# A graph network kernel: attention and router edges with a deeper look-ahead

**Trace summary.** How to read it: one execution, slowest core, us unless ns; L and a number is a source line. 1 busy time by engine, 2 the same in 40 slices (tenths; PEclk the granted TensorE clock), 3 DMA queues, 4 the chain that set the end, 5 groups by cost and what they waited for, 6 DMA issues and landing times. The chain is left out here.

```text
span 5680.6 us, 68008 instructions
## 1 busy us (share of the span) xinstructions
PE 4069.4 (72%) x17728; PEld 2577.8 (45%) x17730; DVE 3234.5 (57%) x10150; ACT 2202.9 (39%) x3971; POOL 2802.4 (49%) x2922
## 2 busy tenths in 40 slices
PE   6477779898889995667777776541666766666676
PEld 5433545555556664444444444340334443434343
DVE  7655355453544556677777776753555555555555
ACT  3222212222222233555555554032444444444444
POOL 0264365564554202666666666015555555555553
PEclk9988889999999997887777776855777788777877
DMA  2223111111111004444444444121111111111111
GB/s 53 74 62 89 44 40 34 28 39 25 38 36 25 17 1 137 118 119 119 118 118 119 119 118 107 59 51 25 27 29 30 29 30 30 30 29 31 27 30 22
DMA packets 277159, 323.15 MB, mean 57 GB/s; under 512 B 78502, under 2 KB 232004, under 8 KB 276796
## 3 DMA queue, kind: packets, MB, share of 16 engines
q0 software_dynamic: 105328, 175.77, 15.1%
q1 hardware_dynamic: 171468, 143.20, 9.1%
HBM read 288.85 MB, written 29.89 MB: 56 GB/s over the span
## 5 line engine op out<-in xcount | busy, mean ns | idle before, releaser
L2715 POOL DMA_INDIRECT st_rows<-tabr,router_rsrc x1072 | 1016.0, 948 | 808.7 <-DVE st_part L2911 490.8
L2134 POOL DMA_INDIRECT all_XT<-tab,graph_gsrc x880 | 862.1, 980 | 466.2 <-issue 237.4
L1392 POOL DMA_INDIRECT st_rows<-tab,graph_gsrc x748 | 739.1, 988 | 636.3 <-PE st_pe L1415 385.1
L2165 PE MATMUL st_po<-all_XT,st_hot 128*128 128x264 f32 x1760 | 592.7, 475 | 381.3 <-issue 267.6
L1645 ACT ACTIVATE st_h<-st_ph,st_shift,st_scale 128x448 f32<-128x448 f32 x448 | 320.5, 723 | 841.6 <-PE st_ph L1503 604.0
L2165 PEld LDWEIGHTS st_po<-all_XT,st_hot 128*128 128x128 f32 x1760 | 364.0, 224 | 567.4 <-issue 352.8
L2745 PE MATMUL st_po<-st_part,st_hotb 128*128 128x60 bf16 x1072 | 86.5, 209 | 595.7 <-issue 469.8
L2316 DVE TENSOR_TENSOR gat_sum<-gat_sum,st_po 128x264 f32 x880 | 374.9, 426 | 208.4 <-PE st_po L2165 119.1
L2772 PE MATMUL st_py<-st_w,st_hid 128*128 128x256 f32 x1568 | 487.0, 465 | 0.6 <-ACT st_hid L2819 0.5
L2760 PE MATMUL st_px<-all_XT,st_w 128*128 128x512 f32 (+1 forms) x832 | 469.5, 719 | 3.8 <-ACT st_hid L2819 3.8
L1732 DVE TENSOR_TENSOR gcn_acc<-gcn_acc,st_pe 128x65 f32 x748 | 166.4, 222 | 462.6 <-PE st_pe L1415 289.7
(11 more groups left out here) (487 smaller groups left out, 7486.9 us busy)
## 6 DMA issues: line engine op xcount, KB each, us to landing
st_bc<-drowr SPq DMA_DIRECT2D x268, 128.0 KB
st_bc<-drow SPq DMA_DIRECT2D x220, 128.0 KB
st_rows<-tabr,router_rsrc POOLq DMA_INDIRECT x1072
all_XT<-tab,graph_gsrc POOLq DMA_INDIRECT x880
xtd<-tab_xt SPq DMA_DIRECT2D x98, 128.0 KB, 2.5
all_XT<-xtd SPq DMA_DIRECT2D x98, 128.0 KB
st_rows<-tab,graph_gsrc POOLq DMA_INDIRECT x748
tab<-gat_sum SPq DMA_DIRECT2D x7, 924.0 KB
```

The lines of the kernel that those rows point to most:

```text
L1392: g.indirect_dma_start(self.rows[:, b, u, :], None, self.R.tab0, bass.IndirectOffsetOnAxis(self.R.gsrc[:, t:t + 1], 0)).then_inc(self.s_ro ...
L2134: g.indirect_dma_start(self.rows[:, b, u, :], None, self.R.tab1, bass.IndirectOffsetOnAxis(self.R.gsrc[:, t:t + 1], 0)).then_inc(self.s_ro ...
L2165: t.matmul(self.po[:, m % self.BANKS, 0:GROW], self.hot[:, q % self.HOTF, u], self.rows[:, q % self.ROWS, u, :], start=True, stop=True).th ...
L2715: g.indirect_dma_start(self.rows[:, b, u, :], None, self.R.tabr, bass.IndirectOffsetOnAxis(self.R.rsrc[:, t:t + 1], 0)).then_inc(self.s_ro ...
```

**Timings so far.**

| what | us |
|---|---|
| median of 3 executions | 5697.82 |
| lowest and highest | 5693.95, 5717.81 |
| the profiled execution, and its span | 5682.37, 5680.6 |
| TensorE, VectorE, ScalarE, GpSimd busy | 4069.4 (72%), 3234.5 (57%), 2202.9 (39%), 2802.4 (49%) |
| mean granted TensorE clock | 0.828 |

**Reference program.**

```python
h = (x @ W).reshape(N, H, C)
e = leaky_relu(a_src[src] + a_dst[dst], 0.2)           # one number per edge and head
ex = exp(e - segment_max(e, dst)[dst])
alpha = ex / (segment_sum(ex, dst)[dst] + 1e-16)
out = segment_sum(h[src] * alpha[:, :, None], dst)      # attention: 8 heads x 32; router: 4 heads x 4
...
k, v = inst_norm(k), inst_norm(v)                       # heads of 64, of qkv = x @ w_qkv
dots = einsum('bhnd,bhne->bhde', k, v)                  # runs beside the attention edges
...
for ei in range(4):                                     # experts, run beside the router edges
    g = where(topk_i == ei, w, 0).sum(-1)
    out = out + g * (gelu(x @ W1[ei] + b1[ei]) @ W2[ei] + b2[ei])
```

**Patch.** In both stages VectorE scales (and in the router splits) the rows of group q+2 at the end of turn q, in place of group q+1 in the middle of it; the four adds of a group are no longer interrupted. The rows have 8 buffers in place of 6 (attention) and 10 in place of 6 (router); the router has one more buffer of one-hots and of split parts. The features for `keys` have 2 buffers in place of 3. TensorE issues the scores three groups ahead in place of two, behind the dense work of the turn. One of the four matmuls of `keys` goes into every turn, where two had gone into every second turn. ScalarE does `weight` ahead of `turned`, which runs one group further ahead.

```diff
 class Stage2
-    ROWS = 6
+    ROWS = 8
-    XTB = 3
+    XTB = 2
 tensor:
-        def sums(q, us):
-            if 0 in us:
-                t.wait_ge(self.s_msg, q + 1)
-                t.wait_ge(self.s_hb, q + 1)
-            for u in us:
+        def sums(q):
+            t.wait_ge(self.s_msg, q + 1)
+            t.wait_ge(self.s_hb, q + 1)
+            for u in range(GROUP):
...
-        def keys(n, half):
-            if half == 0:
+        def keys(n, b):
+            half, c = divmod(b, C)
+            if b == 0:
                 t.wait_ge(self.s_xt[n % self.XTB], 16 * (n // self.XTB + 1))
-            if 2 * n + half:
+            if c == 0 and 2 * n + half:
                 t.wait_ge(self.s_sq, 2 * n + half)
                 t.wait_ge(self.s_kc, 2 * n + half)
-            for c in range(C):
-                mm = t.matmul(self.pkv[:, :], self.xtb[:, n % self.XTB, c],
-                              self.wkv[:, c, half * 512:(half + 1) * 512], start=(c == 0), stop=(c == C - 1))
-            mm.then_inc(self.s_kvp, 1)
+            mm = t.matmul(self.pkv[:, :], self.xtb[:, n % self.XTB, c],
+                          self.wkv[:, c, half * 512:(half + 1) * 512], start=(c == 0), stop=(c == C - 1))
+            if c == C - 1:
+                mm.then_inc(self.s_kvp, 1)
...
+        scores(2)
         for q in range(self.GROUPS):
             n, b = divmod(q, 4)
-            sums(q, (0, 1))
-            scores(q + 2)
-            if b in (0, 2) and n < W:
-                keys(n, b // 2)
-            sums(q, (2, 3))
+            sums(q)
+            if n < W:
+                keys(n, b)
+            scores(q + 3)
             if b == 3 and 1 <= n <= W:
                 outer(n - 1)
 scalar:
+        turned(3)
         for q in range(self.GROUPS):
-            turned(q + 3)
+            weight(q + 2)
+            turned(q + 4)
             if b == 2 and 1 <= n <= W:
                 root(n - 1)
-            weight(q + 2)
 vector:
         message(0)
+        message(1)
...
             exponents(q + 2)
             one_hot(q + 5)
-            add(q, ws, (0, 1))
-            message(q + 1)
-            add(q, ws, (2, 3))
+            add(q, ws)
+            message(q + 2)
 class Stage3
-    ROWS = 6
-    HOTB = 5
+    ROWS = 10
+    HOTB = 6
-    PARTB = 3
+    PARTB = 4
 tensor:
+        scores(2)
         for q in range(self.GROUPS):
             sums(q)
-            scores(q + 2)
             for what, pair, k in self.steps[q]:
...
+            scores(q + 3)
 scalar:
+        turned(3)
         for q in range(self.GROUPS):
-            turned(q + 3)
+            weight(q + 2)
+            turned(q + 4)
...
-            weight(q + 2)
 vector:
         message(0)
+        message(1)
...
             add(q, ws)
-            message(q + 1)
...
+            message(q + 2)
```

More of the change, by code:

```diff
@@ L2048, in __init__ @@
         at += 2 * self.KV
-        self.xtb = self.store(R, at, self.XTB * C * P).rearrange("p (k c t) -> p k c t", k=self.XTB, c=C)
-        assert at + self.XTB * C * P <= C * NP
+        assert at <= C * NP
+        self.xtb = f.sb("xtb", [P, self.XTB, C, P])
         self.sq = f.sb("sq", [P, self.KV])
@@ L2308, in message, with add @@
                 .then_inc(self.s_msg, 1)
-        def add(q, ws, us):
-            for u in us:
+        def add(q, ws):
+            for u in range(GROUP):
                 v.wait_ge(self.s_sum, GROUP * q + u + 1)
```

**Forecast.** No single engine was taken to bound either stage; VectorE-TensorE coupling paced the attention, the message hand-off made waits in the router. 5698 - 97 (attention) - 196 (router) = 5405 us; predicted 5410 us, range 5280 to 5640.

**Effect.** Change in run time: +0.37%.

| what | before | after |
|---|---|---|
| median of 17 executions each | 5704.0 | 5721.22 |
| lowest and highest | 5682.24, 5717.81 | 5715.73, 5733.43 |
| the profiled execution, and its span | 5682.37, 5680.6 | 5720.76, 5719.0 |
| mean granted TensorE clock | 0.828 | 0.843 |

The ratio after to before is 1.0037, with a 95% interval of 1.0026 to 1.0048: the change made the kernel 0.4% slower. I had predicted 5410 us.

What follows compares the result with a forecast made beforehand.

Steps and rivals of the forecast that it cites:

- No single engine bounds either stage; the coupling of VectorE and TensorE paces the attention: Attention, 5.94 us a group: TensorE busy 4.35, VectorE 4.30, GpSimd needing 5.07 but waiting for TensorE's sums.
- VectorE should then work nearly without a stop, 5.5 us a group, 97 us saved: Attention: with sums no longer waiting for this turn's message and adds unbroken, 0.44 us saved on each of 220 groups.
- GpSimd's floor: Attention: least time a group's four gathers need on GpSimd, 0.96 us each and 0.31 between two, 5.07 us.
- The router goes from 6.87 to 6.1 us a group, 196 us saved: Router: 0.77 us saved on 268 groups, 206 us, less some 10 before the experts start; floor of 5.1 not reached.
- the message of one group ahead: Router: hand-off through VectorE's message, made one group ahead, said to cause TensorE's 246.4 us wait in 900 before sums.
- The strongest adverse case: Both stages: feature queue stops; router scores behind experts' burst, message behind takes; 0.3 us longer each group, 5845 us; slower 0.12.
- TensorE busier should not lower its clock: Both stages: TensorE's granted clock, 0.78 and 0.79 before the change, should not fall when TensorE is busier.

**Why the prediction was wrong.**

**The main cause.** The change does take away the waits that it was aimed at, and the time comes back because TensorE's completions are seen late while GpSimd issues gathers one behind another. In the attention after, once in every cycle of four groups, the signal of the scores came 7.0 us, that of the last sums 4.2 us and that of the keys 3.4 us after the recorded ends of these matmuls, all within 0.22 us and in order, once GpSimd had stopped. VectorE waited 2.88 us for the first of them. Of its idle time over 1100 us of attention a signal that was over 1 us late ended 143.9 of 163.0 us after, and 25.2 to 78.4 of 214.0 before, by how the signals of a burst are paired with their matmuls. With half of the gathers left out, and TensorE's work in full, no signal of the two stretches looked at (in the attention and in the router) came over 0.83 us late (with all gathers up to 9.2 and 10.4), four attention groups fell from 23.83 to 20.66 us, and the kernel took 4998.69 us; the kernel before with the same half left out took 5227.07 (one execution each). There the change was worth 4.4%; with all gathers it is worth -0.4% (5704.0 to 5721.22, ratio 1.0037).

**"No single engine bounds either stage; the coupling of VectorE and TensorE paces the attention": right for before, but it was not the only thing at that length.** With half of the gathers the old order still needed 22.8 us for four groups on average (median 23.62) in place of 23.9, so its own waits account for most of the length. But GpSimd stood at the same length in a loop of its own. Its 16 gathers with the 0.31 us between two take 20.3 us, and about twice in a cycle, when it had no free buffer, the 0.31 us became 2.04 us, which adds 3.5. Such a pause ends with the signal of a sum, and that signal came 1.87 us (before) or 1.36 us (after) behind the end of the last gather in the median, GpSimd starting 0.2 to 0.3 us later. The pauses summed to 4.2 us a cycle before and after, and to 4.2 to 4.4 with the attention's part alone, with the keys in pairs, with three feature buffers and with six row buffers. That signals and pauses hold each other in this way is read from these times; only the half of the gathers tests it.

**"VectorE should then work nearly without a stop, 5.5 us a group, 97 us saved": wrong, and this is the step that failed.** The attention took 1580.5 us before and 1579.5 after. The estimate added up busy times and small gaps on VectorE and took GpSimd's floor as gathers alone, 5.07 us a group. GpSimd's waits for the sums (121.9 us in 59 waits, 2 us each) I had read as the effect of slow sums, which a better order would take away. They stayed, and with them a group stayed at 23.83 / 4 = 5.96 us: VectorE had a wait of some 3 us a cycle for signals of scores that the estimate put at nothing. The order itself did what was expected of it: with half of the gathers VectorE was busy for 252 of 300 us, and a group took 20.66 / 4 = 5.2 us, better than my 5.5.

**"The router goes from 6.87 to 6.1 us a group, 196 us saved": wrong, with the sign too.** The router took 1870.4 us before and 1908.9 after. TensorE's wait before its sums, 246.4 us in 900, did vanish, and 250.0 us of waits before its scores took its place. The profile names no releaser for the old wait; that it was the message of one group ahead was my inference. But of VectorE's idle time in 1400 us a late signal ended 376.2 of 520.1 us before and 416.7 of 485.8 after: it waited less for scores (181.2 and 127.4 us before, 66.2 and 47.6 after) and began to wait for sums (177.3 us) and more for the experts' products. The gathers held the router already before: with half of them it fell from 1870.4 to 1469.3 us in the old order and from 1908.9 to 1352.6 in the new. Part of that fall is GpSimd's own work made less, since the new order's median cycle of 17.06 us lies below the 20.0 us that 16 gathers take, so the share of late signals in the router is not measured by it.

**The 38 us that the router got longer.** They come from the router's part of the change: with the attention's part alone the kernel took 5705.29 us, ratio 0.9975 (0.9951 to 0.9999), router 1875.2. The larger rings are some 0.3% of it: with six row buffers and all else changed the ratio was 1.0005 (0.9987 to 1.0023) and the router 1887.9. They show ahead of the experts, where the first 23 reductions of scores took 156.1 us before, 177.4 after and 147.0 with six buffers. Deeper rings let GpSimd run longer without a pause; that this is how they cost time was argued and not measured apart. Some 18 us are left to the new order (from the 24th reduction on even 27: 1669.3 before, 1696.6 with six buffers), and no single part of it was found at fault: with the message ahead of the takes the router took 1895.6 us (kernel 5721.05).

**The strongest adverse case, two mechanisms at 0.3 us a group each way: both there, neither costly.** The feature queue did stop, for up to 20.1 us against 8.5 before, but with three feature buffers its longest stop was 10.2 us and the attention kept its cycle, 23.87. That kernel did take 5631.22 us (ratio to before 0.9857, 0.9825 to 0.9889), so the change with a third feature buffer is faster than the kernel before; against the kernel after it gained 32 us ahead of the attention and 70 us in the router, neither of which uses these buffers; with the accompanying move of the zeros alone it took 5728.05. Why the third buffer helps there is open. And the scores belong behind the burst of experts: ahead of it the kernel took 5814.44 us (ratio 1.0173, 1.0138 to 1.0207).

**"TensorE busier should not lower its clock": right, and of no use.** The mean granted clock rose from 0.828 to 0.843, and in the attention stretch from 0.78 to 0.84 (both between the levels of 1.2 and 2.4 GHz), at the same length. This stage, which waited for signals, gained nothing from it. The Trainium skill, "Perfetto Trace Analysis", section "Tensor Engine Instruction (MATMUL, LD_WEIGHTS)", would have warned me that the end of a matmul in a record is a model and that its signal comes behind it; the trace has 3.4 to 7.0 us in the cycle shown, and up to 9.2 us in the attention.

**What stays open.** The half of the gathers takes away both their issue on GpSimd and their data. Whether it is the one or the other that holds TensorE's signals back was not tried. The times fit either: in the attention before, the middle half of the first signals of such bursts came 1.46 to 1.64 us after the end of the last gather instruction, and 0.09 to 0.17 us before the last packet of the gathers' queue had ended. Nor does the trace tell whether the matmuls or only their signals were late. Not tried either was a second buffer for the scores, which would let VectorE and TensorE run further apart.

**What to carry to other kernels.**

Before you take a wait away, compare the time at which the awaited semaphore was raised with the end of the instruction that raises it: where they differ by microseconds, a better order only moves the wait (here from the sums to the scores, at 23.9 us a cycle both times). Don't take the pauses of an engine that is nearly full for slack until you have shown what ends them: GpSimd had 20.3 us of gathers in a cycle of 23.9, and the rest, its pauses, stayed whatever the order and the number of buffers. Where the suspect is a stream of indirect gathers, leave half of them out in both kernels; the difference of the two says what the change is worth without them (228 us) and the level says what they cost.

**What the runs showed of the hardware.**

- In the kernel after, signals of matmuls came up to 10.4 us after the recorded ends while GpSimd issued indirect gathers back to back, in bursts once it had stopped (scores of the attention 2.06 us after the last gather in the median). With half of the gathers left out it was 0.83 us at most in the kernel after and 2.39 us in the one before. GpSimd takes 0.94 us for such a gather and 0.30 us between two.
- In the kernel after, the waits view put VectorE's waits for the scores in 2400 to 3300 us (114.1 us in 38 waits) on a DMA of features; in the cycle looked at, the signal that came last was TensorE's, raised 0.02 us ahead of the start.
- Code that was the same in all builds, 2200 us of it ahead of the attention, took from 2198.1 to 2248.9 us in the profiled executions, 2%, by edits of later stages. A difference of half a per cent between two builds should be looked for by stages before it is laid on the edit.
